# Attention stages of an eight-stage kernel: sigmoid rounding one slot earlier; softmax with two heads per row group, one run of rotary products, context before remainders

## The diff under test

In the sigmoid part, the input transposes go from behind `weighted` in slot 5 to slot 4, rounding (`round_hi`, `round_lo`, and `values`) goes from slot 0 to slot 5 of the iteration before, where `round_hi` stands ahead of the last `weights`; `stack(., 0)` goes from slot 1 to slot 0 and waits for the first remainder alone. In the softmax part, heads that are neighbours share 32 output rows (16 each), so that the output is half as wide: the copies move 256 columns in place of 512, 4 transposes take the place of 8, and one multiplication takes the place of two. The second pair of products and their sum go from behind `row_max` of slot 0 to behind the first pair in slot 5 of the iteration before; `context` goes ahead of `round_lo` in slot 1.

```diff
@@ softmax, TensorE: weighted
+            V = [c.V[:, s % 3, t].rearrange("p h i -> p (h i)") for t in range(T)]
             for b in range(2):
-                r = 2 * pr + b
+                starts = [ROWS * (4 * g + 2 * pr + b) - ROWS // 2 * b for g in range(G)]
                 for g in range(G):
-                    pe.matmul(c.O[g * ROWS:(g + 1) * ROWS, 0, b * L:(b + 1) * L],
-                              c.V[:, s % 3, 0, 4 * g + r, :], c.probs[:, 3 * pr + g // 2, b, 2 * (g % 2):2 * (g % 2) + 2, :],
-                              start=True, stop=False, skip_group_check=True)
+                    pe.matmul(c.O[g * ROWS:(g + 1) * ROWS, 0, 0:L], V[0][:, starts[g]:starts[g] + ROWS],
+                              c.probs[:, 3 * pr + g // 2, b, 2 * (g % 2):2 * (g % 2) + 2, :],
+                              start=b == 0, stop=False, skip_group_check=True)
...
@@ softmax, TensorE: out_transposes
             for t in range(T):
-                for r in range(G):
-                    mm = pe.transpose(c.A[:, t, r * P:(r + 1) * P], c.OT[:, r, t * P:(t + 1) * P], c.ident[:])
+                for pr in range(2):
+                    mm = pe.transpose(c.A[:, t, 0:L].rearrange("p (g a i) -> p g a i", g=G, a=2)[:, :, pr, :], c.OT[:, pr, t * P:(t + 1) * P], c.ident[:])
@@ softmax, ScalarE: o_copy
-            act.copy(c.OT[:, 2 * pr:2 * pr + 2].rearrange("p r l -> p (r l)"), c.O[:, 0]).then_inc(e["ot"].sem, 1)
+            act.copy(c.OT[:, pr], c.O[:, 0, 0:L]).then_inc(e["ot"].sem, 1)
@@ softmax, VectorE: context
-            for t in range(T):
-                sums = c.A[:, t].rearrange("p (r g i) -> p r g i", r=G, g=G)[:, :, :, 0:HD]
-                out = c.ctx_sb[:, t, :].rearrange("p (g r d) -> p r g d", g=G, r=G)
-                dve.tensor_tensor(out, sums, c.rinv[:, t].unsqueeze(3).broadcast_to((P, G, G, HD)), ALU.mult)\
-                    .then_inc(e["ctx"].sem, 1)
+            dve.tensor_tensor(c.ctx_sb[:].rearrange("p t (n d) -> p t n d", d=HD), heads[:, :, :, 0:HD],
+                              rinv.unsqueeze(3).broadcast_to((P, T, NH, HD)), ALU.mult).then_inc(e["ctx"].sem, T)
@@ softmax, VectorE: order of the slots
                 if j == 0:
-                    if self.live(k + 2):
-                        products(k + 2, 1)
-                        rotate(k + 2)
+                    pass
                 elif j == 1:
+                    if self.live(k - 1):
+                        context(k - 1)
                     if self.live(k + 2):
                         round_lo(k + 2)
-                    if self.live(k - 1):
-                        context(k - 1)
...
                     if self.live(k + 3):
                         products(k + 3, 0)
+                        products(k + 3, 1)
+                        rotate(k + 3)
@@ sigmoid, TensorE
             if j == 0:
-                pe.wait_ge(e["lo"].sem, e["lo"].at(s))
+                pe.wait_ge(e["lo"].sem, e["lo"].at(s, 1))
...
-                if j == 1 and self.live(k + 1):
+                if j == 0 and self.live(k + 1):
                     stack(k + 1, 0)
...
+                if j == 4 and self.live(k + 2):
+                    x_transposes(k + 2)
+                if j == 5 and self.live(k):
+                    weighted(k, 0)
@@ sigmoid, ScalarE
-                if j == 0 and self.live(k + 1):
-                    round_hi(k + 1)
...
                 if j == 5 and self.live(k + 1):
                     k_copy(k + 1)
+                if j == 5 and self.live(k + 2):
+                    round_hi(k + 2)
                 if self.live(k):
                     weights(k, j)
@@ sigmoid, VectorE
-                if j == 0 and self.live(k + 1):
-                    round_lo(k + 1)
-                    values(k + 1)
+                if j == 5 and self.live(k + 2):
+                    round_lo(k + 2)
+                    values(k + 2)
```

More of the change, by code:

```diff
@@ L438, in weighted @@
                 pe.wait_ge(e["ot"].sem, e["ot"].at(s, 1))
+            V = [c.V[:, s % 3, t].rearrange("p h i -> p (h i)") for t in range(T)]
             for b in range(2):
-                r = 2 * pr + b
+                starts = [ROWS * (4 * g + 2 * pr + b) - ROWS // 2 * b for g in range(G)]
                 for g in range(G):
-                    pe.matmul(c.O[g * ROWS:(g + 1) * ROWS, 0, b * L:(b + 1) * L],
-                              c.V[:, s % 3, 0, 4 * g + r, :], c.probs[:, 3 * pr + g // 2, b, 2 * (g % 2):2 * (g % 2) + 2, :],
-                              start=True, stop=False, skip_group_check=True)
+                    pe.matmul(c.O[g * ROWS:(g + 1) * ROWS, 0, 0:L], V[0][:, starts[g]:starts[g] + ROWS],
+                              c.probs[:, 3 * pr + g // 2, b, 2 * (g % 2):2 * (g % 2) + 2, :],
+                              start=b == 0, stop=False, skip_group_check=True)
                 for g in range(G):
-                    mm = pe.matmul(c.O[g * ROWS:(g + 1) * ROWS, 0, b * L + P:(b + 1) * L],
-                                   c.V[:, s % 3, 1, 4 * g + r, :], c.probs[:, 3 * pr + 2, b, g, :],
-                                   start=False, stop=True, skip_group_check=True)
+                    mm = pe.matmul(c.O[g * ROWS:(g + 1) * ROWS, 0, P:L], V[1][:, starts[g]:starts[g] + ROWS],
+                                   c.probs[:, 3 * pr + 2, b, g, :], start=False, stop=b == 1, skip_group_check=True)
             mm.then_inc(e["pv"].sem, 1)
@@ L725, in context @@
                 dve.wait_ge(e["ctxt_ps"].sem, e["ctxt_ps"].at(s - 1))
-            dve.reciprocal(c.rinv[:], c.A[:].rearrange("p t (r g i) -> p t r g i", r=G, g=G)[:, :, :, :, HD])\
-                .then_inc(e["rinv"].sem, 1)
+            heads = c.A[:, :, 0:L].rearrange("p t (n i) -> p t n i", i=ROWS // 2)
+            rinv = c.rinv[:].rearrange("p t a b -> p t (a b)")
+            dve.reciprocal(rinv, heads[:, :, :, HD]).then_inc(e["rinv"].sem, 1)
             dve.wait_ge(e["rinv"].sem, e["rinv"].at(s))
-            for t in range(T):
-                sums = c.A[:, t].rearrange("p (r g i) -> p r g i", r=G, g=G)[:, :, :, 0:HD]
-                out = c.ctx_sb[:, t, :].rearrange("p (g r d) -> p r g d", g=G, r=G)
-                dve.tensor_tensor(out, sums, c.rinv[:, t].unsqueeze(3).broadcast_to((P, G, G, HD)), ALU.mult)\
-                    .then_inc(e["ctx"].sem, 1)
+            dve.tensor_tensor(c.ctx_sb[:].rearrange("p t (n d) -> p t n d", d=HD), heads[:, :, :, 0:HD],
+                              rinv.unsqueeze(3).broadcast_to((P, T, NH, HD)), ALU.mult).then_inc(e["ctx"].sem, T)
         def residual(s):
@@ L848, in stack @@
             else:
+                pe.wait_ge(e["lo"].sem, e["lo"].at(s))
                 pe.wait_ge(e["qs"].sem, e["qs"].at(s))
```

## What the kernel has to compute

```python
q, k = apply_rope(q), apply_rope(k)                 # layers 0 and 1
scores = einsum('bnqh,bnkh->bnqk', q, k) / sqrt(8)
attn = softmax(where(causal, scores, min), axis=-1)
ctx = einsum('bnqk,bnkh->bnqh', attn, v)            # then ctx @ wo
# layer 2: attn = sigmoid of the scaled score, zero above the diagonal
```

## Baseline

| what | value |
|---|---|
| time, median of 3 runs | 1564.92 us |
| profiled execution, time | 1554.45 us |
| profiled execution, span | 1552.5 us |
| PE busy | 1281.7 us (83%) |
| VectorE (DVE) busy | 961.0 us (62%) |
| ScalarE (ACT) busy | 745.8 us (48%) |
| GpSimd (POOL) busy | 600.9 us (39%) |
| chain that ended last | PE 65%, DVE 11%, issue 9%, POOL 7%, ACT 5% |

### One profiled run, no edit

The page is one execution under the profiler, slowest core; times in us unless marked ns, Lnnn a source line. Parts: engine busy times, 40 slices in busy tenths (PEclk is TensorE's granted clock), DMA queues, the critical chain, the costliest instruction groups (busy, mean ns, idle before and its releaser), DMA issues.

```text
span 1552.5 us, 32356 instructions
## 1 busy us (share of the span) xinstructions
PE 1281.7 (83%) x11776; PEld 1023.8 (66%) x11776; DVE 961.0 (62%) x2545; ACT 745.8 (48%) x1338; POOL 600.9 (39%) x945
## 2 busy tenths in 40 slices
PE   4899999995099379999998664888859999998887
PEld 3566666664099256777776453666639999996576
DVE  3577777745368466778877295344325666665766
ACT  1355656633044145656665353776644555553332
POOL 0144444432724663555554332676541011002433
PEclk8699999965589668999999687998779999999989
DMA  7200000000122210000000000000000000000001
GB/s 266 90 1 2 1 1 1 2 1 9 48 71 73 95 28 1 2 1 2 2 2 2 1 1 1 1 2 2 1 1 2 1 1 2 1 2 1 1 21 35
DMA packets 32685, 30.24 MB, mean 19 GB/s; under 512 B 4673, under 2 KB 29329, under 8 KB 31889
## 3 DMA queue, kind: packets, MB, share of 16 engines
q1 hardware_dynamic: 30480, 23.98, 5.0%
q0 software_dynamic: 2048, 4.20, 0.9%
HBM read 17.95 MB, written 10.22 MB: 18 GB/s over the span
## 4 chain that ended last, share of the span: by engine, by line
PE 65%; DVE 11%; issue 9%; POOL 7%; ACT 5%; DMA 1%; SPq 0%; POOLq 0%; DVEq 0%; ACTq 0%
PE O L1660 8%; PE S L378 7%; PE A L332 4%; PE O L442 4%; PE O L2138 3%; PE S L1642 2%; PE A L354 2%; PE S L1644 2%; PE S L1643 2%; PE S L368 2%; POOL rstd L177 2%; PE A L355 2%; PE O L446 2%; PE S L873 2%; PE A L852 2%
## 5 line engine op out<-in xcount | busy, mean ns | idle before, releaser
L237 POOL TENSOR_SCALAR_AFFINE_SELECT probs<-probs 128x512 f32<-128x512 f32 (+1 forms) x192 | 151.2, 788 | 381.1 <-ACT probs L583 381.1
L583 ACT ACTIVATE probs<-S 128x1024 f32<-128x1024 f32 x192 | 196.9, 1026 | 164.8 <-PE S L378 164.6
L693 DVE TENSOR_REDUCE nm<-S 128x4 f32<-128x1024 f32 x128 | 156.3, 1221 | 67.2 <-PE S L378 65.8
L1728 ACT ACTIVATE probs<-S,eb 128x256 f32<-128x256 f32 x256 | 107.7, 473 | 118.2 <-PE S L1644 118.2
L173 POOL TENSOR_TENSOR ve<-mv,eps 128x2 f32<-128x2 f32 x112 | 22.1, 197 | 352.6 <-DVE mv L165 352.6
L1660 PE MATMUL O<-ew,probs 128*128 128x128 f32 x1024 | 138.5, 278 | 0.3 <-ACT probs L1728 0.2
L1660 PEld LDWEIGHTS O<-ew,probs 128*128 128x128 f32 x1024 | 125.7, 192 | 5.2 <-ACT probs L1728 3.6
L952 ACT ACTIVATE probs<-S 128x1024 f32<-128x1024 f32 x96 | 96.5, 1035 | 35.7 <-PE S L873 35.4
L378 PEld LDWEIGHTS S<-KS,QS 32*128 32x128 f32 x1024 | 74.9, 193 | 58.5 <-issue 58.5
L378 PE MATMUL S<-KS,QS 32*128 32x256 f32 (+1 forms) x1024 | 111.4, 317 | 0.0
L1875 DVE SCALAR_TENSOR_TENSOR probs<-O,sc,probs 128x128 f32<-128x128 f32 x224 | 68.3, 347 | 63.6 <-PE O L1660 58.8
(11 more groups left out here) (380 smaller groups left out, 3294.4 us busy)
## 6 DMA issues: line engine op xcount, KB each, us to landing
ew<-in_w SPq DMA_DIRECT2D x2, 2048.0 KB
moe_rows<-zeros SPq DMA_DIRECT2D x1, 2944.0 KB, 11.8
probs<-moe_rows SPq DMA_DIRECT2D x23, 128.0 KB, 2.5
ew<-in_w SPq DMA_DIRECT2D x2, 1024.0 KB
out<-X SPq DMA_DIRECT2D x16, 128.0 KB, 1.8
moe_made<-ctx_sb SPq DMA_DIRECT2D x12, 128.0 KB, 1.8
moe_made<-ctxT SPq DMA_DIRECT2D x11, 128.0 KB, 1.8
probs<-in_spread SPq DMA_DIRECT2D x1, 1024.0 KB, 5.1
```

Source lines behind the costliest of these rows:

```text
L237: pool.affine_select(block, block, [[0, heads], [1, P]], ALU.is_ge, 0.0, base=0, channel_multiplier=-1)\
L583: act.activation(c.probs[:, n].rearrange("p b g l -> p b (g l)"), c.S[:, 1], ACT.Exp, scale=self.scale)\
L693: dve.tensor_reduce(c.nm[:, 1, 2 * pr:2 * pr + 2, 2 * u:2 * u + 2], c.S[:, 0].rearrange("p b (g k) -> p b g k", g=2), AX.X, ALU.max, negat ...
L1728: act.activation(w["h"][:, x % 2, j], c.S[:, x % 2, bank, col:col + L], ACT.Relu, bias=w["b1"][:, x * self.NJ + j:x * self.NJ + j + 1]).th ...
```

## A guess before measuring

The prediction took TensorE to bound all three attention parts, with VectorE's handovers deciding. From 1565 us, softmax +35 (layer 0 +14, layer 1 +21) and sigmoid -13 gave 1587; it predicted 1585 us, range 1562 to 1602.

## Measured

Change in run time: +2.5%.

The kernel after the change took 1604.24 us (median of 4 runs, 1598.3 to 1606.51), against 1568.24 us before it (4 runs, 1563.13 to 1578.79). The ratio is 1.0246, 95% interval 1.0202 to 1.029: slower by 2.5%. The ratio and its interval go by the fast runs alone, so the ratio is not exactly that of the two medians. The time came out on the side that was forecast, and 2 us above the stated range. The profiled execution of the kernel before was one of its quick ones (1554.45 us), so the two traces differ by 48.4 us where the medians differ by 36.

A forecast was written before the change was run, and what follows sets the result against it.

The forecast's parts named there:

- The wait before the slot 0 maximum: Softmax, slot 0 row maximum: comes 1.56 us later behind more VectorE work, nearly all becoming TensorE idle time once per sequence.
- What comes back: Softmax: context ahead of remainders returns 0.6 us net in layer 0, some 0.15 in layer 1, leaving +0.95 and +1.4 us.
- the sum held the softmax parts at full clock: Both softmax layers: waits added as plain time, +14 and +21 us over 15 steady iterations each, together +35 us.
- The saving of the new layout: Softmax: four transposes fewer save half of 1.09 us, but TensorE then only waits longer for the slot 1 maximum.
- Sigmoid: Sigmoid part: first stack's wait for the remainders (16.2 us over 15 sequences) goes, last weights come 0.85 us later; -13 us.
- The strongest way to the other side: Softmax: shorter copies, transposes and context absorb the longer VectorE run; about 1545 us; faster by over 1% given 0.13.

## Looking back

### Why the prediction was right in direction and too small

The measured outcome is slower by 36 us at the medians. Its main cause is the run of both pairs of products and their sum on VectorE ahead of the slot 0 row maximum: with that run alone put back the kernel took 1533.86 us, 70 us less than with it, and less than the 1565.47 us of the kernel before. By the traces of the two, layer 0 grew by 45 us with the run (276.1 to 321.3) and layer 1 by 19 (285.2 to 304.6). The wait itself makes some 20 us in each. The other 25 us in layer 0 are a fall of TensorE's clock; in layer 1 the clock is lost with the new layout whether the run is there or not.

**The wait before the slot 0 maximum, right.** The prediction said that 1.56 us more on VectorE turn nearly all into idle time of TensorE. TensorE idled 1.28 us there; the run alone made the iterations 1.4 us longer in both layers at full clock (18.11 to 19.50, 18.24 to 19.59), and on top of the rest of the change 1.36 us in both (17.30 to 18.66, 18.26 to 19.62).

**What comes back, roughly right.** It gave +0.95 us per sequence for layer 0 and +1.4 for layer 1. At full clock the iterations grew by 0.55 (18.11 to 18.66) and 1.35 us. Context ahead of the remainders returned about the 0.6 us of the forecast in layer 0: with the run alone 19.50, with context ahead too 18.83. The new layout returned another 0.17 us there, which the forecast had put at nothing. Over 15 iterations each this is 8 and 20 us, 28 in place of 35.

**The step that failed: the sum held the softmax parts at full clock.** It priced waits as waits. The term that was left out is what TensorE's idling does to its clock, and it was the largest: with matmuls that compute nothing put into the two waits of TensorE (before `pass1` of slot 1 in both layers, and for ScalarE's copy in layer 1), and the results coming no sooner, the kernel took 1549.2 us in place of 1604.24, with the granted clock of the steady iterations of both softmax parts at 1.00. So 55 us of the kernel after were clock. The two-part reading is direct in the traces: in layer 0 of the kernel after, iterations of 18.66 us and of 22.4 to 22.7 us nearly alternate, the second kind with a mean granted clock of 0.77.

In an iteration of 22.42 us that mean stands for 0.46 of it, 10.3 us, at the lower of the two levels, 1.2 GHz. The iteration lost 3.76 us against its neighbour of 18.66 us: TensorE is busy 4.05 us longer and idles 0.29 us less. The Trainium skill, in "TensorE: Matmul & The Clock Gate", section "Terms", puts the penalty at the time at the lower clock times the part of the clock taken away; as an estimate that is 5.2 us here, and this trace shows less, 3.76 us. The same page of the Trainium skill, in "HAM oscillation — how this bites in real kernels", tells of a kernel whose matmul groups wait some 3 to 5 us for data and are back at the lower clock each time; here much shorter waits, 1.1 to 1.3 us for VectorE and ScalarE, go with the fall, and not in every iteration that has them.

**The saving of the new layout, wrong in sign.** The prediction took four transposes fewer to be worth nothing, as TensorE would only wait longer. That is nearly true at full clock and was left there. Idle time took the place of work: in layer 1 TensorE waited 1.09 us in place of 0.65 for ScalarE's copy, and in layer 0 a wait of 0.45 us opened behind the transposes. With the old layout in the otherwise whole change the kernel took 1574.36 us, 30 us less; the steady iterations of layer 0 did not lose their clock at all, and in layer 1 three of 12 did in place of 8. With the run of products put back and the new layout kept, 10 of 12 in layer 1 still lost clock. So layer 0 lost its clock this often only with the run and the layout together, and layer 1 with the layout, the run there or not. How the layout does it is not shown: the waits differ in length and in place, and the transposes that kept TensorE busy are gone.

**Sigmoid, right in sign, a third of the size.** The prediction counted -13 us from the removed wait for the remainders. With the sigmoid order alone the kernel took 1529.38 us against 1565.47, -36 us. Between the traces the part went from 167.8 to 142.7 us, -25. At full clock the iteration went from 10.10 to 9.53 us, 9 us over the part, so the wait itself gave back less than the 13 us counted; the other 16 are clock again: before, that part had stretches at 0.50, with iterations of 13.1 us, and after it had almost none. A mean clock of 0.87 over the part stood in the trace of before and was not used. The last 11 of the 36 us are what the median of the kernel before lies above its profiled execution. They may be more clock lost in the same part, as it took 186.3 us in the trace of another kernel with the same sigmoid instructions; no trace of a median run shows it.

**The strongest way to the other side** was that shorter copies, transposes and context absorb the longer run. They absorbed 0.8 of 1.4 us in layer 0 and nothing in layer 1, where the wait for ScalarE holds the slot.

The sum as it should have stood, between the two traces: waits at full clock +28, clock lost in the softmax parts +39 (they grew by 67 us in all), ahead of and between them +6, sigmoid -25, together +48. The medians differ by 36 us, as the profiled execution of the kernel before was 14 us quicker than its median and that of the kernel after 2 us. The +39 are less than the 55 us that filling the waits gave back, as they count only what the kernel after lost beyond the kernel before, and the filled kernel also took less time at the edges of the softmax parts. The kernel before itself ranged from 1548.8 to 1580.15 us; where it loses its clock in each run is the part that stays unsettled.

### What to carry to other kernels

Where TensorE is the bottleneck and waits a little for something in every iteration, read the granted clock iteration by iteration, and price a new wait twice: its length, and the stretch at 1.2 GHz that may follow it. Taking work off TensorE that only makes it wait longer for the same result is not neutral; here it cost 30 us. On a helper engine, look at what stands in its list ahead of the one result that the bottleneck waits for, and keep independent work behind it: two groups of instructions in another slot of the list decided between 2.5% slower and 1.4% faster.

### What the runs showed of the hardware

- Waits of about 1 us in each iteration were enough for the clock to fall from 1.00 to 0.50, but neither their length nor the idle time of the iteration tells which kernel loses it. With waits of 1.28 and 0.45 us (1.85 us idle of 18.66) layer 0 lost it in 7 of 12 steady iterations. With 1.28 and 1.13 us (the run of products alone, 2.5 us idle of 19.50) it lost it in 4 of 12, and with 1.28 us and nothing above 0.3 us beside it (the whole change with the old layout) in none. In layer 1 a wait of 1.09 us without the one of 1.28 (the run put back) went with a loss in 10 of 12. What decides is not shown.
- Matmuls that compute nothing held it: with ten bf16 ones of 128x256 in layer 0, and eight more in layer 1, the steady iterations of the two layers took 18.7 and 19.6 us at 1.00.
- The kernel before spread over 31 us (1548.8 to 1580.15, 19 runs in its last set and 7 in the one before). With the sigmoid order alone changed the spread was 5 us (1526.65 to 1531.26, 4 runs). This fits a loss of clock in the old sigmoid part that differs from run to run: with the same sigmoid instructions the part took 167.8 us in the trace of the kernel before and 186.3 us in that of the run of products alone. Only one run of each kernel has a trace, so it is not shown for the spread.
